# Cross attention's head loop: sums from a column of ones, exponentials by bank, scores and turns in turn

### What does this kernel compute?

```python
def _L1_xattn_ref(x, context, Wq, Wkv, null_kv, Wout, ln_scale, ln_bias):
    q = _split_heads(jnp.einsum('bnd,df->bnf', x, Wq))
    kv = jnp.einsum('bmc,cf->bmf', context, Wkv)
    k, v = jnp.split(kv, 2, axis=-1)
    k, v = (_split_heads(k), _split_heads(v))
    k = jnp.concatenate((nk, k), axis=-2)      # nk, nv: null_kv, one row
    v = jnp.concatenate((nv, v), axis=-2)
    sim = jnp.einsum('bhid,bhjd->bhij', q * scale, k)
    attn = jax.nn.softmax(sim, axis=-1)
    out = jnp.einsum('bhij,bhjd->bhid', attn, v)
    out = jnp.einsum('bnf,fd->bnd', out.transpose(0, 2, 1, 3).reshape(b, -1, INNER), Wout)
    return layernorm(out) * ln_scale + ln_bias
```

### What was edited?

- Each V tile's high part gets a 65th column of ones (the arena grows by 1 KB for it), so the product with V gives the row sum in column 64. The low part of V stands apart, and the product is three of 65, 64 and 65 columns instead of two of 128 and 64. This holds for the first 14 heads; the last two keep the accumulator.
- The exponential goes in four pieces of one bank, each with its own semaphore step.
- TensorE takes one bank of scores, one group of turns, and so on.
- ScalarE copies a head's 65 columns out of bank 7 (VectorE did it before, adding the two halves), VectorE does two subtractions of a head one round later, and the first 14 heads are divided at once.
- The last two heads are divided straight from their banks; the product with V of head 14 stands before the last two groups of turns.
- The instructions that only keep TensorE occupied read another tile.

```diff
-        v3 = [at(64 + 32 * i, [NCH, 8, 2 * DH3], F16) for i in range(2)]
+        v3 = [at(64 + 32 * i, [NCH, 8 * (2 * DH3 + 2)], F16) for i in range(2)]
+        v3_hi = [v[:, :, 0:8 * (DH3 + 2)].rearrange("p c (h d) -> p c h d", h=8) for v in v3]
+        v3_lo = [v[:, :, 8 * (DH3 + 2):].rearrange("p c (h d) -> p c h d", h=8) for v in v3]
...
+                if e == 11:
+                    pool.wait_ge(sem("wn_ready"), 1)
+                    for v in v3_hi:
+                        step(pool.memset(v[:, :, :, DH3:], 1.0))
...
             def scores3(u, j):
-                if j % 2 == 0 and u >= 1:
-                    pe.wait_ge(sem("exp_done"), 2 * (u - 1) + j // 2 + 1)
+                if u >= 1:
+                    pe.wait_ge(sem("exp_done"), n_exp(u - 1, j))
...
                     for c in range(4 * g, 4 * g + 4):
-                        mm(bank(bk, 0, 2 * DH3), pT_hi[u % 2][:, c, :], v3[u // 8][:, c, u % 8, :], start=(c == 0),
-                           stop=False, skip_group_check=True)
-                        last = mm(bank(bk, 0, DH3), pT_lo[u % 2][:, c, :], v3[u // 8][:, c, u % 8, 0:DH3], start=False,
-                                  stop=(c == NCH - 1), skip_group_check=True)
+                        v_hi, v_lo = v3_hi[u // 8][:, c, u % 8, 0:n], v3_lo[u // 8][:, c, u % 8, :]
+                        mm(bank(bk, 0, n), pT_hi[u % 2][:, c, :], v_hi, start=(c == 0), stop=False, skip_group_check=True)
+                        mm(bank(bk, 0, DH3), pT_hi[u % 2][:, c, :], v_lo, start=False, stop=False, skip_group_check=True)
+                        last = mm(bank(bk, 0, n), pT_lo[u % 2][:, c, :], v_hi, start=False, stop=(c == NCH - 1),
+                                  skip_group_check=True)
...
-            for u in range(H3):
-                if u + 1 < H3:
-                    scores3(u + 1, 0)
-                    scores3(u + 1, 1)
+            for u in range(H3 - 1):
+                scores3(u + 1, 0)
                 p_turn(u, 0)
+                scores3(u + 1, 1)
                 p_turn(u, 1)
-                if u + 1 < H3:
-                    scores3(u + 1, 2)
-                    scores3(u + 1, 3)
+                scores3(u + 1, 2)
                 p_turn(u, 2)
+                scores3(u + 1, 3)
                 p_turn(u, 3)
...
+                else:
+                    pv(u - 1)
+            p_turn(H3 - 1, 0)
+            p_turn(H3 - 1, 1)
+            pv(H3 - 2)
+            p_turn(H3 - 1, 2)
+            p_turn(H3 - 1, 3)
...
             for u in range(H3):
+                if u >= 2:
+                    pT_low(u - 2, 2)
+                    pT_low(u - 2, 3)
                 row_max(u)
...
-                elif 1 <= u < H3:
-                    pT_low(u - 1, 1)
-                    pT_low(u - 1, 2)
-                    if u >= 2:
-                        head(u - 2)
-                    pT_low(u - 1, 3)
+                elif u >= 1:
+                    pT_low(u - 1, 1)
             last = H3 - 1
-            den_of(HEADS_A, 2, lambda: pT_low(last, 1), lambda: pT_low(last, 2), lambda: head(last - 1))
-            pT_low(last, 3)
-            head(last)
-            normalise(H3 - 2, 2)
+            den_late(lambda: pT_low(last, 1), lambda: pT_low(last, 2), lambda: pT_low(last, 3))
+            normalise_late(last - 1)
+            normalise_late(last).then_inc(sem("z3_ready"), 1)
...
             for u in range(H3):
+                if u >= 1:
+                    pT_high(u - 1, 3)
                 exp3(u, 0)
+                exp3(u, 1)
+                if u == 0:
+                    fill(1)
+                exp3(u, 2)
+                exp3(u, 3)
...
-                if u == 0:
-                    fill(1)
-                else:
-                    pT_high(u - 1, 3)
-                exp3(u, 1)
...
-                for g in range(3):
-                    pT_high(u, g)
+                pT_high(u, 0)
+                pT_full(u)
+                if 2 <= u < H3 - 1:
+                    head(u - 2)
+                pT_high(u, 1)
+                pT_high(u, 2)
```

More of the change, by code:

```diff
@@ L88, in perceiver_kernel @@
         KB = 256
-        arena = sb("arena", [128, 184 * KB])
+        arena = sb("arena", [128, 185 * KB])
         def at(kb, shape, dt=F32):
             words = int(np.prod(shape)) * (2 if dt in (F16, BF16) else 4) // 4
-            o = int(kb * KB)
+            o = int(kb * KB) + (KB // 2 if kb >= 96 else 0) + (KB // 2 if kb >= 128 else 0)
             v = arena[:, o:o + words]
@@ L116, in perceiver_kernel @@
         wide = sb("wide", [128, W_END])
+        HEADS_A = H3 - 2
+        zx = q_hh[:, :, :].rearrange("p h s -> p (h s)").bitcast(F32)[:, 0:HEADS_A * (DH3 + 1)]\
+            .rearrange("p (h d) -> p h d", d=DH3 + 1)
         ident, causal = cst[:, M_IDENT:M_IDENT + 128], cst[:, M_CAUSAL:M_CAUSAL + 128]
@@ L128, in perceiver_kernel @@
         sel = sb("sel", [128, 3, E1])
-        rT_sb = sb("rT_sb", [128, 3 * S])
+        rT_sb = sb("rT_sb", [128, S])
         rank_t = sb("rank_t", [128, E2, E2])
@@ L136, in perceiver_kernel @@
         nsim0 = unit_s[:, :, 3]
-        sums3, den3 = sb("sums3", [128, 2, H3]), sb("den3", [128, H3])
+        sums3, den3 = sb("sums3", [128, 2, 4]), sb("den3", [128, H3])
         p03, p03T = sb("p03", [128, H3]), rT_sb[0:H3, 0:S]
@@ L176, in perceiver_kernel @@
         o_wT_nat, o_wT = at(127.25, [D]), at(183, [D])
+        r1T = at(94.5, [3 * S])
         v1 = at(182, [K1, H1, 2 * DK1], F16)
@@ L259, in q_halves, with PV_BANK @@
             return slice(2 * (first + skip) + r, 2 * (first + pairs), 2), bank(bk, skip * S, (pairs - skip) * S), pairs - skip
+        def PV_BANK(u):
+            return 7 if u < H3 - 1 else 3
         def turn_bank(t):
             return 4 + t % 3 if t < 4 * H3 - 1 else 0
-        HEADS_A = H3 - 2
         SPREAD_AT, DOWN_LAG, TAIL5 = 2, 4, 2
@@ L275, in n_max, with n_exp @@
             return u + 1 + (u == H3 - 1)
+        EXP_PARTS = tuple(slice(j, j + 1) for j in range(4))
+        def n_exp(u, j):
+            return 4 * u + j + 1
         def n_low(u, g):
@@ L508, in keep_clock @@
                 for _ in range(count):
-                    mm(bank(bk), ident_h[:], q_hh[:, 0:4, :].rearrange("p h s -> p (h s)"))
+                    mm(bank(bk), ident_h[:], q_lo[:, 4:8, :].rearrange("p h s -> p (h s)"))
             last_in = {}
@@ L636, in _ @@
             for s in range(K1):
-                last = mm(bank(5, 256 + s * S, S), rT_sb[0:E1, s * S:(s + 1) * S], rT_sb[0:E1, 2 * S:3 * S])
+                last = mm(bank(5, 256 + s * S, S), r1T[0:E1, s * S:(s + 1) * S], r1T[0:E1, 2 * S:3 * S])
             last.then_inc(sem("g_ps"), 1)
@@ L752, in p_turn @@
                 t = 4 * u + g
[L753 to L757, removed]
+                pe.wait_ge(sem("exp_done"), n_exp(u, g))
+                if 3 <= t < 4 * H3 - 1:
                     before = t - 3
@@ L764, in p_turn @@
                     pe.wait_ge(sem("q3_ready"), t + 2)
-                else:
+                elif t == 2:
                     pe.wait_ge(sem("tile_lo"), NFILL)
@@ L770, in p_turn @@
                 last.then_inc(sem("pT_ps"), 1)
-            PV_BANK = lambda u: 7 if u < H3 - 1 else 3
             def pv(u, quarters=range(4)):
@@ L782, in pv @@
                         pe.wait_ge(sem("pT_lo"), n_low(u, g))
+                    n = DH3 + 1 if u < HEADS_A else DH3
                     for c in range(4 * g, 4 * g + 4):
-                        mm(bank(bk, 0, 2 * DH3), pT_hi[u % 2][:, c, :], v3[u // 8][:, c, u % 8, :], start=(c == 0),
-                           stop=False, skip_group_check=True)
-                        last = mm(bank(bk, 0, DH3), pT_lo[u % 2][:, c, :], v3[u // 8][:, c, u % 8, 0:DH3], start=False,
-                                  stop=(c == NCH - 1), skip_group_check=True)
+                        v_hi, v_lo = v3_hi[u // 8][:, c, u % 8, 0:n], v3_lo[u // 8][:, c, u % 8, :]
[3 more added lines that the diff above has]
+                                  skip_group_check=True)
                 if g == 3:
@@ L816, in _ @@
                     last.then_inc(sem("nvW_ps"), 1)
-                elif u < H3 - 1:
-                    pv(u - 1, range(0, 4))
+                else:
[5 more added lines that the diff above has]
+            p_turn(H3 - 1, 3)
             PROJ = bank(2, 0, D)
@@ L836, in _ @@
             last.then_inc(sem("oT_ps"), 1)
-            pv(H3 - 2, range(0, 4))
             pv(H3 - 1, range(3))
@@ L845, in _ @@
             pe.wait_ge(sem("oT_ready"), 2)
-            for f in range(2, 6):
+            for f in range(2, 4):
                 project(f)
@@ L849, in _ @@
             turn_out(1, 0, 7).then_inc(sem("oT_ps"), 1)
-            project(6)
+            for f in range(4, 7):
+                project(f)
             pe.wait_ge(sem("oT_ready"), 3)
@@ L1101, in fill @@
                     else:
-                        v = v3[p][:, j, :, :]
```

(78 more changed lines are left out.)

### What does the profiler show before the change?

How to read it: one execution, slowest core, us unless ns; L and a number is a source line. 1 busy time by engine, 2 the same in 40 slices (tenths; PEclk the granted TensorE clock), 3 DMA queues, 4 the chain that set the end, 5 groups by cost and what they waited for, 6 DMA issues and landing times.

```text
span 265.4 us, 6067 instructions; the slowest of 8 cores (261.6 to 265.4 us)
## 1 busy us (share of the span) xinstructions
PE 252.5 (95%) x2334; PEld 170.8 (64%) x2334; DVE 217.2 (82%) x457; ACT 214.5 (81%) x457; POOL 147.9 (56%) x168
## 2 busy tenths in 40 slices
PE   4999999999999999999999899999999999999995
PEld 4863564555565565655555577787777778866494
DVE  4648785999999999788976989998999899846483
ACT  2678769798998999999977999999999999805262
POOL 3139567999985445654000169699689688110043
PEclk9999899999998999999999999999999999999999
DMA  6979618213522333220000423123403300000000
GB/s 121 251 239 277 226 15 287 83 59 101 152 87 80 93 120 107 81 79 12 0 1 2 151 87 121 15 106 121 119 2 119 122 2 0 4 1 2 0 5 5
DMA packets 7950, 22.94 MB, mean 86 GB/s; under 512 B 1185, under 2 KB 2162, under 8 KB 7922
## 3 DMA queue, kind: packets, MB, share of 16 engines
q1 hardware_dynamic: 7922, 22.57, 27.3%
HBM read 22.53 MB, written 0.03 MB: 85 GB/s over the span
## 4 chain that ended last, share of the span: by engine, by line
PE 64%; DVE 20%; ACT 10%; POOL 3%; issue 2%; DMA 1%; DVEq 0%; POOLq 0%
PE ps L490 57%; DVE unit_s L1344 9%; ACT arena L1699 7%; PE ps L493 6%; DVE arena L964 3%; POOL arena L339 2%; ACT arena L1499 1%; DVE nmax L1347 1%; DVE q_lo L972 1%; POOL rstd L345 1%; DMA arena<-in_patch_lens 1%; DVE x L972 1%; DVE stats L989 0%; DVE yT L1002 0%; ACT arena L1664 0%
## 5 line engine op out<-in xcount | busy, mean ns | idle before, releaser
L490 PE MATMUL ps<-arena 128*128 128x512 f16 (+8 forms) x1200 | 138.0, 272 | 0.7 <-POOL arena L339 0.5
L1499 ACT ACTIVATE arena<-ps 128x512 f16<-128x512 f32 (+5 forms) x191 | 106.5, 571 | 18.2 <-PE ps L490 10.2
L490 PEld LDWEIGHTS ps<-arena 128*128 128x128 f16 (+3 forms) x1200 | 79.4, 102 | 44.7 <-issue 5.5
L339 POOL TENSOR_TENSOR arena<-arena 128x512 f16<-128x512 f32 (+1 forms) x64 | 70.6, 1117 | 14.3 <-ACT arena L1499 11.0
L964 DVE TENSOR_TENSOR arena<-ps,arena 64x512 f16<-64x512 f32 (+3 forms) x107 | 71.4, 673 | 8.3 <-ACT arena L1499 6.6
L1344 DVE TENSOR_REDUCE unit_s<-ps 128x1 f32<-128x512 f32 (+1 forms) x48 | 40.0, 865 | 2.1 <-PE ps L490 1.0
L972 DVE SCALAR_TENSOR_TENSOR arena<-ps,arena 128x512 f16<-128x512 f32 (+1 forms) x52 | 33.2, 664 | 5.1 <-ACT arena L1499 5.0
L1699 ACT ACTIVATE arena<-ps,nmax 128x1024 f32<-128x1024 f32 x32 | 35.7, 1115 | 1.3 <-DVE nmax L1347 0.6
L493 PEld LDWEIGHTS ps<-cst,arena 128*128 128x128 f32 x265 | 31.1, 141 | 8.2 <-ACT arena L1699 1.0
L493 PE MATMUL ps<-cst,arena 128*128 128x128 f32 x265 | 35.4, 274 | 0.6 <-ACT arena L1699 0.5
L339 POOL TENSOR_TENSOR arena<-wq_sb,arena 128x512 f16<-128x512 f32 x16 | 18.6, 1160 | 28.5 <-ACT wq_sb L1499 28.5
(11 more groups left out here) (226 smaller groups left out, 283.1 us busy)
## 6 DMA issues: line engine op xcount, KB each, us to landing
arena<-in_w SPq DMA_DIRECT2D x16, 512.0 KB, 3.3
arena<-in_w SPq DMA_DIRECT2D x8, 768.0 KB, 4.8
arena<-in_ctxT SPq DMA_DIRECT2D x4, 512.0 KB, 8.3
arena<-in_Wkv SPq DMA_DIRECT2D x2, 512.0 KB, 9.3
arena<-in_Wkv SPq DMA_DIRECT2D x1, 1024.0 KB, 9.4
arena<-in_k_w SPq DMA_DIRECT2D x1, 512.0 KB, 6.4
arena<-in_v_wT SPq DMA_DIRECT2D x1, 512.0 KB, 10.5
wq_sb<-in_Wq SPq DMA_DIRECT2D x1, 512.0 KB, 4.8
```

Of the source, the lines that this page charges most:

```text
L339: return pool.tensor_tensor(o, a, b, ALU.subtract)
L490: return pe.matmul(o, lhsT, rhs, start=start, stop=stop, **k)
L1499: return act.activation(o, i, ACT.Copy, scale=scale)
```

### How fast was the old version?

| | |
|---|---|
| time, median of 3 | 265.76 us (265.18 to 265.79) |
| the profiled execution | 267.12 us, span of its slowest core 265.4 us |
| spans of the 8 cores | 261.6 to 265.4 us |
| TensorE (PE) busy | 252.5 us, 95% of the span |
| VectorE (DVE) busy | 217.2 us, 82% |
| ScalarE (ACT) busy | 214.5 us, 81% |
| GpSimd (POOL) busy | 147.9 us, 56% |

### What did the forecast say?

The prediction took a loop through ScalarE, TensorE and VectorE, not one engine, to bound the cross attention heads: 265.8 - 2.6 (heads) - 0.9 (end) = 262.3 us, range 260.6 to 264.8.

### Did it help?

The kernel now needs 1.0% less time.

The kernel after takes 262.92 us, the kernel before, run on the same chips, 265.70. The ratio is 0.9897 with a 95% interval of 0.9881 to 0.9912: 2.8 us faster. Both medians are over 19 executions, of which 5 and 2 were slow ones with a lower granted clock on some cores; over the others alone they are 262.74 and 265.69.

A forecast was written before the change was run, and what follows sets the result against it.

The forecast's parts named there:

- the one for the heads: Cross attention heads: the loop closes at 4.97 us, 0.19 less per head, 2.6 us over 14 heads.
- the one for the end: Last two heads: one head's products, 1.4 us, move before the last turns; 0.9 us counted as gain.
- a loop through the engines binds and not one engine: Cross attention: exponential frees banks, TensorE fills them, VectorE takes maxima, next exponential; repeats every 5.16 us before the change.
- first scores start at 0.68 us: TensorE waits for a quarter of the exponential, about 0.6 us; scores start 0.68 instead of 1.26 us after the row maximum.
- The second bank 1.5 us later: TensorE's second score bank is done about 1.5 us after the first scores start, at 2.19 us.
- The maxima 1.30 + 1.32 us: VectorE's row maxima: 1.30 us for two banks, then 1.32 and 0.16 to the end of the last.
- 48 narrow products take 1.4 us: TensorE's products per head, 48 instead of 32: about 1.4 us, from 27 to 29 ns each in the last stage.
- this is no more than the 32 wider ones took: TensorE's 48 products take no more than the 1.52 us of before; it needs some 4.9 us a head.
- ScalarE would have room: ScalarE in each head gives up two sum reads and takes one small copy; no time was given.

### Why was the prediction right, and where it was off?

The forecast was 262.3 us in a range of 260.6 to 264.8, with the faster side likely. The time is 262.92 us against 265.70, and faster for the reason that was given: the loop of a head became shorter. That the number came so close is in part luck: of its two terms the one for the heads was 0.36 us too small and the one for the end 0.59 too large.

**Main cause.** One head of the cross attention takes 4.91 us instead of 5.155. Over the 15 heads between the first and the last row maximum that is 78.58 - 75.62 = 2.96 us, of 3.27 in all between the first maximum and the end of the projection; from there to the last operation before the output is stored the traces agree to 0.02 us (27.68 and 27.70). Twelve of the 15 distances shrank by 0.24 us; the first didn't change, the second grew by 0.04 and the last shrank by 0.16. Three parts of the change carry it, and none can be left out. With the exponential put back in two pieces the head took 5.34 us and the kernel 267.80; with TensorE's order put back to pairs 5.11 and 264.93; with the accumulator of the row sum put back on every piece 5.23 and 266.41. Each part undone costs 0.43, 0.20 and 0.32 us a head. Together that is far more than the 0.24 gained, so they are not gains to be added: each keeps the next limit from taking over.

**That a loop through the engines binds and not one engine: right; that it is the loop of exponential, scores and maxima alone: shown for before only.** Before, the maxima's loop held the head: the exponential started 0.03 us behind the end of the maximum (188.93 and 188.90), while ScalarE's last copy, from 188.28 on, would have let it start some 0.17 us earlier. After, a second loop is as long, which the prediction didn't have: first piece of the exponential, all scores and turns of a head on TensorE, ScalarE's copy of the last turned group, next exponential (0.75 to the first scores, 3.67 from there to the last copy, 0.49 to the next exponential, 4.91 us). When a third of the products with V was left out, TensorE stood idle 0.29 us a head, and the head kept its 4.91 us; with ScalarE's copy of each head moved to VectorE as well it was 4.91 again. So no single engine holds it. Which of the two loops does stays open.

**That first scores start at 0.68 us, half of the old piece: too short.** They start 0.78 us after the end of the maximum (189.30 to 190.08). An exponential of 512 columns takes 0.69 us, one of 1,024 1.12: some 0.26 us (2 x 0.69 - 1.12) don't shrink when the piece is halved. The Trainium skill, page "ScalarE: Activation LUTs", section "What ACT_TABLE_LOAD costs", gives 280 ns + 0.833 N ns for an instruction whose bias is a pointer, which makes an estimate of 0.71 and 1.13 us here. The traces agree to 0.02 us.

**The second bank 1.5 us later: right, 1.50. The maxima 1.30 + 1.32 us: too long.** They took 2.46 us (186.68 to 189.14): 1.14 from the start of the maximum over two banks to that of the next (187.82), and 1.32 for the two of one bank each. The 1.32 is right. The 1.30 is too long for the first: the one row of that length in the chain of before is of the two maxima of one bank each, and the 1.30 that pass there from the start of the maximum over two banks (186.11) to the next (187.41) hold 0.16 of waiting for the third bank's scores. The errors of 0.10 too little and 0.16 too much partly cancelled: 4.97 forecast, 4.90 by the same sum (0.78 + 1.50 + 2.46 + 0.16).

**That 48 narrow products take 1.4 us: right. That this is no more than the 32 wider ones took: not quite.** They take 1.43 us from the first to the next scores. The 1.52 us of the 32 is the length of a record that includes the tail of the last product; the record of the 48 is 1.59 us long. They cost 0.07 us more a head, and TensorE, forecast at 4.9 us a head, needs all of the 4.91.

**That ScalarE would have room: true by 0.12 us, and not for the reason given.** It was left out of the sum with "gives up two sum reads and takes one small copy". But four pieces take 2.29 us to the next instruction's start (184.43 to 186.72), what two with their accumulators took before, so the reads that were saved went into two more fixed parts, and the copy of 65 columns adds 0.11. The profile lists ScalarE as busy 4.91 of 4.91 us. Its last copy, though, starts 0.60 us behind the one before, where 0.48 is the distance without a wait, so its own work is 4.79 us. With the accumulators back, 0.09 us more on each of four pieces, it grew to 5.15, in a head of 5.23. That this much room was left is luck of the numbers; the argument didn't give it.

**The end, 0.9 us: the mis-sized term; it gave 0.31.** The product with V of the head before the last did move forward. But the last head is paced by ScalarE, which the estimate passed over: there the accumulator stays on all four pieces, they start 0.66 us apart, and the last read is over at 226.95, 3.31 us after the start of the maximum, where it was 2.98 (227.80, 224.82). So the copies and with them VectorE's first subtraction come 4.90 us after it, where it was 4.56. With the exponential in two pieces the end took 9.80 us and not 10.03, so about 0.23 of what is missing goes to the four pieces. What the move alone gave was not run.

The sum was 2.6 + 0.9 = 3.5; measured inside the stage it is 2.96 + 0.31 = 3.27. The median of the whole time moved by 2.8. The time is that of the slowest of 8 cores, whose first row maximum varies by microseconds from core to core (142.21 and 148.02 us in one execution), and that scatter may hide 0.5 us. It doesn't touch the cores that reach the stage first: of the profiled executions, the core with the earliest first maximum (142.35 us before, 142.15 after) went from 261.6 to 258.1 us, and 3.3 of these 3.5 us stand behind that maximum.

### What carries over to other kernels?

Where three engines hand a bank round, halving the piece on the first engine shortens the loop by the wait for the first consumer, as long as the fixed cost of an instruction is paid from something that leaves that engine, here the accumulator reads. Reorder all the engines together: with two copies ahead of the next exponential, bunching the turns on TensorE cost 0.20 us a head. Relieving an engine that the profile lists as busy 100% does nothing if a loop as long stands behind it. Look at the distances between starts on that engine first, as overlapping records hide a short wait, and take work away in a test before optimising it.

### What did the runs show of the hardware?

- Products of 64 or 65 columns, each with its own 128x128 weight load and accumulating into one region, follow each other every 30 ns (48 in 1.43 us) at a granted clock of 1.00. Two of three in a row load the same weights, and the distance is the same.
- The accumulator output of an exponential adds 0.09 us to the distance between two of them (0.66 and 0.57 us at 512 columns), though the read is listed with 0.2 to 0.4 us: most of it overlaps on ScalarE. TensorE, which waits for the read, starts 0.25 us later (1.00 against 0.75 us behind the start of the first piece).
- Strict turns between 16-bit products of 512 columns and transposes of 32-bit data cost TensorE nothing: two products and four turns take 0.86 us (185.18 to 186.04), against 0.88, half of the 1.75 that four products and eight turns took in before (185.03 to 186.78).
- ScalarE copies of 512 columns that don't wait start 0.47 to 0.48 us apart, exponentials with a pointer as bias 0.57. Their records are 0.60 to 0.66 and 0.68 to 0.70 us long and overlap, so a wait of up to 0.12 us leaves the engine listed as busy throughout.
